# ScalarE copies one tile of scores in four to SBUF, and VectorE takes that tile's maxima from the copy

### Which function is being tuned?

```python
h = tokens(x)                                  # patches @ W + b, plus a position table
q, k, v = heads(norm(h) @ Wq.T + bq), ...      # [4, 12, 3136, 16]
scores = einsum("bhid,bhjd->bhij", q, k) / sqrt(16)
scores = scores + chebyshev_bias(alphas)       # of i and j, one [3136, 3136] plane per head
probs = softmax(scores, axis=-1)
h = h + einsum("bhij,bhjd->bhid", probs, v)    # heads put side by side
h = h + quantised_ffn(norm(h))                 # 192 -> 768, gelu, 768 -> 192, rounded to 16 levels
```

### Which lines change?

In every step the first tile (index 0 modulo 4) is copied by ScalarE from its PSUM bank to one of three buffers of 128 x 448 FP32 in SBUF (`copied`). The bank is then free for TensorE (`s_copied`). VectorE reduces tiles 1, 2 and 3 from PSUM as before, and behind them tile 0 from the copy (`copy_read`). ScalarE's copy stands ahead of the step's first exponential; in the seventh tile of queries it stands where the tile falls.

```diff
+    EVERY = PER_STEP
+    COPIES = MAXES // EVERY
+    CB = 3
...
+        copied = sb("copied", [128, CB, TILE], FP32)
...
-                pe.wait_ge(s_read, base + (t + 1))
+                if t >= SB and by_copy(t - SB):
+                    pe.wait_ge(s_copied, n * COPIES + ((t - SB) // EVERY + 1))
+                else:
+                    pe.wait_ge(s_read, n * PLAIN + (plain_before(t - SB) + 1 + SB if t >= SB else t + 1))
...
+            def copy_scores(g, n, t):
+                i = t // EVERY
+                act.wait_ge(copy_read, n * COPIES + (i + 1))
+                act.wait_ge(s_full, n * MAXES + (t + 1))
+                nc.scalar.copy(copied[:, (first_bank[g] + i) % CB, :], s_ps[:, (first_bank[g] + t) % SB, 0:TILE]).then_inc(s_copied, 1)
...
                         act.wait_ge(pv_done, n * STEPS + (step + 1))
                         for r in range(PAIRS):
+                            copies(tiles[0:2] if r == 0 else tiles[2:3])
                             act.wait_ge(st_full, n * (PAIRS * STEPS) + (PAIRS * step + r + 1))
                             nc.scalar.activation(P[:, (g + step) % PB, r, :, :], st_ps[:, r, :, 0:TILE], ACT.Exp).then_inc(p_done, 1)
+                        copies(tiles[3:])
...
                 for t in ts:
+                    if by_copy(t):
+                        continue
                     k, r, m, e = of_tile(t)
                     dve.wait_ge(s_full, n * MAXES + (t + 1))
                     nc.vector.reduce_max(tile_max[:, e, r, k, m:m + 1], s_ps[:, (first_bank[g] + t) % SB, 0:TILE], axis=AX.X).then_inc(s_read, 1)
+                    if by_copy(t + 1):
+                        i = t // EVERY
+                        k, r, m, e = of_tile(i * EVERY)
+                        dve.wait_ge(s_copied, n * COPIES + (i + 1))
+                        nc.vector.reduce_max(tile_max[:, e, r, k, m:m + 1], copied[:, (first_bank[g] + i) % CB, :], axis=AX.X).then_inc(copy_read, 1)
```

More of the change, by code:

```diff
@@ L604, in attention_phase @@
     LEAD = CHUNKS * PER_STEP
+    EVERY = PER_STEP
+    COPIES = MAXES // EVERY
+    CB = 3
     assert MAXES % SB == 1 and STEPS % PB == 1 and GROUPS == SB == PB
+    assert COPIES % CB == 1 and CB == GROUPS and LEAD % EVERY == 0
     first_bank = [(g - 1) % SB for g in range(GROUPS)]
@@ L639, in attention_phase @@
             sem("a_" + n) for n in ("s_full", "s_read", "max_done", "neg_done", "hi_done", "lo_done"))
+        s_copied, copy_read = sem("a_s_copied"), sem("a_copy_read")
         turned, rows_done, shift_in = (sem("a_" + n) for n in ("turned", "rows_done", "shift_in"))
@@ L665, in of_tile, with by_copy, plain_before, step_tiles @@
             return (*divmod(j, PAIRS), m, e)
+        def by_copy(t):
+            return t % EVERY == 0
+        def plain_before(t):
+            return t - -(-t // EVERY)
+        PLAIN = plain_before(MAXES)
+        def step_tiles(it, k, left):
+            if it < TILES - 1:
+                step = it * CHUNKS + k
+                return False, range(LEAD + PER_STEP * step, LEAD + PER_STEP * (step + 1)) if left else range(0)
+            return True, range(LEAD * (k - 2) // (CHUNKS - 2), LEAD * (k - 1) // (CHUNKS - 2)) if left == 2 and k >= 2 else range(0)
         @block.sync
@@ L723, in _, with score_max @@
         def _(pe):
-            def score_max(g, base, t):
+            def score_max(g, n, t):
                 k, r, m, e = of_tile(t)
                 at = slice(e * HALF_ROWS, e * HALF_ROWS + MAX_ROWS)
-                pe.wait_ge(s_read, base + (t + 1))
+                if t >= SB and by_copy(t - SB):
+                    pe.wait_ge(s_copied, n * COPIES + ((t - SB) // EVERY + 1))
+                else:
+                    pe.wait_ge(s_read, n * PLAIN + (plain_before(t - SB) + 1 + SB if t >= SB else t + 1))
                 nc.tensor.matmul(s_ps[:, (first_bank[g] + t) % SB, 0:TILE], A[g][at, r, 0, k * CHUNK:(k + 1) * CHUNK],
@@ L774, in body @@
                         last = it == TILES - 1
[L775 to L780, removed]
+                        further, tiles = step_tiles(it, k, left)
+                        mg, mn = (nng, n + 1) if further else (ng, n)
                         ready = n * (PAIRS * STEPS) + (PAIRS * step + 1)
@@ L785, in body @@
                         for t in tiles[0:2]:
-                            score_max(mg, base, t)
+                            score_max(mg, mn, t)
                         pe.wait_ge(p_done, ready)
@@ L822, in context @@
                 nc.scalar.copy(ctx_sb[:], o_ps[:, 0:TILE]).then_inc(o_copied, 1)
+            def copy_scores(g, n, t):
[3 more added lines that the diff above has]
+                nc.scalar.copy(copied[:, (first_bank[g] + i) % CB, :], s_ps[:, (first_bank[g] + t) % SB, 0:TILE]).then_inc(s_copied, 1)
             def body(b, g, n, left):
+                ng, nng = (g + 1) % GROUPS, (g + 2) % GROUPS
                 for it in range(TILES):
@@ L827, in body, with copies @@
                         step = it * CHUNKS + k
+                        further, tiles = step_tiles(it, k, left)
+                        mg, mn = (nng, n + 1) if further else (ng, n)
+                        def copies(part):
+                            for t in part:
+                                if by_copy(t):
+                                    copy_scores(mg, mn, t)
                         act.wait_ge(pv_done, n * STEPS + (step + 1))
                         for r in range(PAIRS):
+                            copies(tiles[0:2] if r == 0 else tiles[2:3])
                             act.wait_ge(st_full, n * (PAIRS * STEPS) + (PAIRS * step + r + 1))
                             nc.scalar.activation(P[:, (g + step) % PB, r, :, :], st_ps[:, r, :, 0:TILE], ACT.Exp).then_inc(p_done, 1)
+                        copies(tiles[3:])
                         if it and k == 0:
@@ L834, in body, with first @@
                 context(n, TILES - 1)
-            groups(act, lambda: None, body)
+            def first():
+                for t in range(0, LEAD, EVERY):
+                    copy_scores(1, 0, t)
+            groups(act, first, body)
         @block.vector
@@ L842, in _ @@
             dve.sem_inc(max_done, 1)
+            dve.sem_inc(copy_read, CB)
             for g in range(GROUPS):
@@ L857, in tiles @@
                     nc.vector.reduce_max(tile_max[:, e, r, k, m:m + 1], s_ps[:, (first_bank[g] + t) % SB, 0:TILE], axis=AX.X).then_inc(s_read, 1)
+                    if by_copy(t + 1):
[3 more added lines that the diff above has]
+                        nc.vector.reduce_max(tile_max[:, e, r, k, m:m + 1], copied[:, (first_bank[g] + i) % CB, :], axis=AX.X).then_inc(copy_read, 1)
                 if ts[-1] == MAXES - 1:
-                    dve.wait_ge(s_read, n * MAXES + (MAXES + SB))
+                    dve.wait_ge(s_read, n * PLAIN + (PLAIN + SB))
+                    dve.wait_ge(copy_read, n * COPIES + (COPIES + CB))
                     nc.vector.reduce_max(row_max[:].rearrange("p e r c -> p (e r c)"), tile_max[:].rearrange("p e r c m -> p (e r c) m"),
```

### What did one profiled run look like?

One profiled execution on the slowest core, in us unless ns is written; L12 is line 12 of the kernel. 1 busy time (PEld: TensorE's weight loads), 2 busy tenths in 40 slices (PEclk: granted clock), 3 DMA queues, 4 the chain that ended last, 5 costly groups with the idle time before them and its releaser, 6 DMA issues. The chain is left out here.

```text
span 6143.1 us, 131700 instructions
## 1 busy us (share of the span) xinstructions
PE 5723.1 (93%) x44912; PEld 2051.9 (33%) x44912; DVE 5203.4 (85%) x9698; ACT 4041.7 (66%) x4877; POOL 194.9 (3%) x151
## 2 busy tenths in 40 slices
PE   7899867999999999999999999999999999999666
PEld 5322212333333333333333333333333333311344
DVE  4577757999999999999999999999999999800488
ACT  3211102777777777777777777777777777799367
POOL 2100000000000000000000000000000000000221
PEclk9655556999999999999999999999999999999878
DMA  6511134002020020030300301103002000000521
GB/s 162 130 46 51 48 64 65 6 6 43 5 33 17 5 44 6 5 43 6 42 6 6 42 6 23 27 5 43 6 5 43 6 5 6 6 6 6 169 58 40
DMA packets 183348, 205.68 MB, mean 33 GB/s; under 512 B 52641, under 2 KB 172132, under 8 KB 182692
## 3 DMA queue, kind: packets, MB, share of 16 engines
q1 hardware_dynamic: 169768, 188.13, 15.3%
q10 hardware_dynamic: 12992, 9.64, 0.6%
HBM read 117.87 MB, written 79.23 MB: 32 GB/s over the span
## 5 line engine op out<-in xcount | busy, mean ns | idle before, releaser
L857 DVE TENSOR_REDUCE tile_max<-s_ps 128x1 f32<-128x448 f32 x7700 | 4263.0, 616 | 183.8 <-PE s_ps L729 127.7
L831 ACT ACTIVATE P<-st_ps 128x896 f32<-128x896 f32 x4200 | 3624.4, 915 | 1180.3 <-PE st_ps L734 1175.0
L734 PE MATMUL st_ps<-A,B 64*128 64x448 bf16 x16800 | 2323.0, 350 | 23.9 <-issue 8.6
L729 PE MATMUL s_ps<-B,A 63*128 63x448 bf16 x7700 | 2104.2, 360 | 108.4 <-DMA B<-kb_scratch 82.0
L743 PE MATMUL o_ps<-P,V 128*17 128x448 f32 x16800 | 1987.4, 545 | 0.7 <-ACT P L831 0.7
L729 PEld LDWEIGHTS s_ps<-B,A 63*128 63x128 bf16 x7700 | 547.0, 93 | 2184.1 <-DVE tile_max L857 1862.0
L734 PEld LDWEIGHTS st_ps<-A,B 64*128 64x128 bf16 x16800 | 939.8, 95 | 633.8 <-ACT P L831 252.5
L471 DVE TENSOR_REDUCE tile_max<-s_ps 128x1 f32<-128x448 f32 x700 | 410.5, 620 | 163.2 <-PE s_ps L355 146.7
L743 PEld LDWEIGHTS o_ps<-P,V 128*17 128x17 f32 x16800 | 279.1, 95 | 464.5 <-issue 433.8
L1083 DVE RECIPROCAL rec<-c_ps 112x48 f32<-112x48 f32 x28 | 12.5, 448 | 410.3 <-PE c_ps L1026 409.8
L355 PE MATMUL s_ps<-B,A 63*128 63x448 bf16 x700 | 272.7, 550 | 64.8 <-DVE tile_max L471 64.7
(11 more groups left out here) (123 smaller groups left out, 1673.9 us busy)
## 6 DMA issues: line engine op xcount, KB each, us to landing
qk_scratch<-parts SPq DMA_DIRECT2D x84, 336.0 KB, 2.5
A<-qk_scratch SPq DMA_DIRECT2D x144, 196.0 KB, 14.9
B<-qk_scratch SPq DMA_DIRECT2D x144, 196.0 KB, 17.1
ctx_scratch<-ctx_sb SPq DMA_DIRECT2D x84, 224.0 KB, 1.9
cx<-ctx_scratch SPq DMA_DIRECT2D x28, 672.0 KB, 5.3
v_scratch<-v_sb SPq DMA_DIRECT2D x28, 357.0 KB, 4.1
V<-v_scratch SPq DMA_DIRECT2D x12, 816.0 KB, 30.5
pe_sb<-in_pe SPq DMA_DIRECT2D x28, 336.0 KB, 4.6
```

Source lines behind the costliest of these rows:

```text
L729: nc.tensor.matmul(s_ps[:, (first_bank[g] + t) % SB, 0:TILE], A[g][at, r, 0, k * CHUNK:(k + 1) * CHUNK], B[g][at, r, 0, m * TILE:(m + 1) * ...
L734: return nc.tensor.matmul(st_ps[:, r, e, 0:TILE], B[g][at, r, s, k * CHUNK:(k + 1) * CHUNK], A[g][at, r, s, it * TILE:(it + 1) * TILE], st ...
L831: nc.scalar.activation(P[:, (g + step) % PB, r, :, :], st_ps[:, r, :, 0:TILE], ACT.Exp).then_inc(p_done, 1)
L857: nc.vector.reduce_max(tile_max[:, e, r, k, m:m + 1], s_ps[:, (first_bank[g] + t) % SB, 0:TILE], axis=AX.X).then_inc(s_read, 1)
```

### What were the times without the change?

| | |
|---|---|
| time, median of 3 runs | 6151.28 us (6146.85 to 6152.48) |
| time of the profiled execution | 6144.89 us |
| its span | 6143.1 us |
| TensorE busy | 5723.1 us (93%) |
| VectorE busy | 5203.4 us (85%) |
| ScalarE busy | 4041.7 us (66%) |
| VectorE, maxima of tiles, 7700 | 4263.0 us busy, 616 ns each |
| ScalarE, exponentials, 4200 | 3624.4 us busy, 915 ns each |
| TensorE granted clock from 1000 to 5650 us | 0.99 to 1.00 of full |

### Did it help?

The edit saved 1.6% of the run time.

The changed kernel took 6054.83 us (median; 6042.86 to 6063.32), the kernel before 6151.61 us beside it: a ratio of 0.9843, 95% interval 0.9823 to 0.9862. The profiled executions differ by 95.2 us (span 6143.1 before, 6047.9 after).

The account below looks back on a forecast made before the run. The prediction took VectorE, with four reductions per step, as the bound: about 0.04 us saved over 1925 steps gives 77 us, less 10 us for the seventh tile of queries, hence 6084 us, range 6025 to 6175 us.

Parts of the forecast that it names:

- VectorE sets the pace: Where the change acts, VectorE was said to take 23 tiles without a gap in 12.90 us, 2.23 us per four.
- The 0.74 us that TensorE's weight load for the next maxima stands: Idle time of TensorE until a tile has been read, 0.74 us, given as support for VectorE being the limit.
- The read from SBUF saves about 0.04 us: VectorE's reduction of the copied tile was to overlap its neighbours better and last few ns less, gaining about 0.04 us.
- The overlap of 0.09 us: Two neighbouring VectorE instructions reading SBUF were taken to overlap by 0.09 us, against 0.058 us for tiles from PSUM.
- buys nothing while VectorE is full: ScalarE's copy frees the PSUM bank without VectorE, sparing TensorE one wait; the claimed gain from this was nothing.
- The copy fits into ScalarE's 0.52 us of idle time: ScalarE's added 534 ns copy was to fall into 0.52 us of standing, delaying the exponentials by about 0.1 us at most.
- The prediction's way to a slower kernel: ScalarE's 2.26 us plus 0.05 us of unhidden handover sets a 2.31 us step, near 6270 us; chance of slower 0.27.
- 10 us off for the seventh tile of queries: There some copies stand behind both exponentials and hold a bank longer; 10 us was taken off the gain.

### Why the prediction's number held and its mechanism did not

The main cause of the measured 97 us: the step was a loop through one PSUM bank, and ScalarE leaves that bank sooner than VectorE did. The four tiles of a step (0 to 3) go round three banks, so tile 3 can be written only when tile 0 has been read; behind tile 3 stand the values and the next tile 0 in TensorE's one order. Either reader starts about 0.40 us behind the start of tile 0's matmul. VectorE needs 0.62 us for it, ScalarE's copy 0.53 us. Tile 3 goes 1.08 us behind tile 0 before and 0.98 us after, and the plain step (no copy of `ctx` in it) falls by the same amount, from 2.247 to 2.153 us. Shortening that one read by other means does the same: with VectorE reading only half of tile 0 and no copy at all, the step was 2.121 us and the time 5938.0 us; with VectorE reading only half of tile 2, which is the same relief outside the loop, the step stayed at 2.247 us.

Point by point:

- "VectorE sets the pace", taking its tiles without a gap: wrong, and this is the step that failed. It was read from a joined row, 23 tiles in 12.90 us, and from an average distance of 0.558 us. The single starts of VectorE in a plain step lie 0.53, 0.53, 0.54 and 0.64 us apart; the fourth distance is a wait for tile 0, hidden because it is little longer than the read itself. VectorE needs at most 2.12 us, not 2.23: with ScalarE copying only half of tile 0 it did four full reads in steps of 2.121 us. The 0.74 us that TensorE's weight load for the next maxima stands, read as a wait for VectorE, were no sign of it either: the same 0.74 us stand there in every run, also at a step of 2.121 us, while the matmuls of the values run.
- The read from SBUF saves about 0.04 us: wrong. With only the source of tile 0 moved to SBUF the kernel took 6144.25 us against 6150.54 (ratio 0.9978 to 1.0021), and the next read began 0.53 us later, as behind a read from PSUM. The overlap of 0.09 us was taken from another kind of instruction, `TENSOR_SCALAR` on 1344 columns, and the 0.058 us against it is an average that holds the hidden wait: where the data is ready, reductions from PSUM of 0.61 us start 0.53 us apart, an overlap of 0.08 us.
- The bank freed by ScalarE "buys nothing while VectorE is full": wrong, since VectorE was not full; this is the whole gain. The Trainium skill, VectorE: DVE Perf Modes, gives ScalarE in the same table of the TRN2 errata 172 cycles on PSUM at 1.2 GHz; for 448 columns I estimate 517 ns by it, and 592 ns for VectorE. By that rule the trace agrees in sign and roughly in size: 0.53 against 0.62 us.
- The copy fits into ScalarE's 0.52 us of idle time and the exponentials come at most 0.1 us later: held for a plain step. The exponentials began 0.82 us behind tile 0 after and 0.79 us before.
- The prediction's way to a slower kernel, in which ScalarE sets a step of 2.31 us: it did not come about, and ScalarE does not set the step of 2.153 us either, though its records leave hardly an idle moment. The copy begins 0.39 us behind tile 0, as soon as VectorE's read did in the kernel before when it waited for that tile (0.40 us), so it is tile 0 that it waits for. It follows the second exponential by 0.92 us, and elsewhere in the changed kernel a copy follows an exponential by 0.82 us:

```profile
2569.47 0.92 ACT L869 ACTIVATE P<-st_ps 128x896 f32<-128x896 f32 x1 [0.22 <-PE st_ps L760]
...
2570.29 0.53 ACT L850 COPY copied<-s_ps 128x448 f32<-128x448 f32 x1
```

With 0.43 us from the copy to the first exponential and 0.81 us to the second, ScalarE needs at most 0.43 + 0.81 + 0.82 = 2.06 us.

- 10 us off for the seventh tile of queries: right in sign, too small, and not the only loss. At 0.094 us in each of 1925 steps the gain would be 181 us. In ten groups the first six tiles of queries fell from 338.6 to 328.2 us a group where 14.1 were to be had, and the seventh rose from 61.4 to 61.8 us. Three reasons can be read. In the last two groups with maxima (from 4526 us on, some 300 steps) the step of the changed kernel is 2.230 us:

```profile
4701.20 0.93 ACT L869 ACTIVATE P<-st_ps 128x896 f32<-128x896 f32 x1
...
4701.72 0.36 PE L755 MATMUL s_ps<-B,A 63*128 63x448 bf16 x2
...
4702.19 0.53 ACT L850 COPY copied<-s_ps 128x448 f32<-128x448 f32 x1
...
4702.78 0.09 PEld L755 LDWEIGHTS s_ps<-B,A 63*128 63x128 bf16 x1 [0.19 <-ACT copied L850]
...
4703.95 0.36 PE L755 MATMUL s_ps<-B,A 63*128 63x448 bf16 x2
```

There the copy begins 0.47 us behind its tile instead of 0.39, tile 3 goes 1.06 us behind tile 0 instead of 0.98, and the step is 0.077 us longer: the loop once more, and about 23 of the lost microseconds. ScalarE stands idle for some 0.06 us ahead of the copy. These groups' code stands outside the kernel's loop over the images, and ScalarE's wait for the tile (line 849) is an instruction of its own there; whether this is why the copy begins later was not tried.

In a step in which ScalarE also copies `ctx`, the copy of tile 0 waits behind it:

```profile
2410.72 0.36 PE L755 MATMUL s_ps<-B,A 63*128 63x448 bf16 x2
...
2411.00 0.55 ACT L844 COPY ctx_sb<-o_ps 128x448 f32<-128x448 f32 x1
...
2411.41 0.57 ACT L850 COPY copied<-s_ps 128x448 f32<-128x448 f32 x1
...
2412.04 0.09 PEld L755 LDWEIGHTS s_ps<-B,A 63*128 63x128 bf16 x1 [0.45 <-ACT copied L850]
```

This is the changed kernel's timeline; the copy starts 0.69 us behind its tile instead of 0.39, and the weights of tile 3 are loaded 1.32 us behind tile 0 instead of 0.98. Such steps take 2.44 us, and the step behind each is longer too, some 18 us in all. In the seventh tile of queries, five-tile steps shift the copied tile away from the first place, and the loop closes through VectorE again. The changed kernel there:

```profile
2571.47 0.36 PE L755 MATMUL s_ps<-B,A 63*128 63x448 bf16 x2
...
2571.90 0.53 ACT L850 COPY copied<-s_ps 128x448 f32<-128x448 f32 x1 [0.26 <-PE s_ps L755]
...
2572.54 0.09 PEld L755 LDWEIGHTS s_ps<-B,A 63*128 63x128 bf16 x1 [0.21 <-DVE tile_max L903]
...
2573.71 0.36 PE L755 MATMUL s_ps<-B,A 63*128 63x448 bf16 x2
```

Here the second tile of the step is the copied one; the last waits for VectorE to have read the first, and the step is 2.24 us long as before the change. This is read from one step; in all, the seventh tile rose by 0.4 us a group where some 2.4 us were to be had, some 27 us in ten groups. How much of that comes from copies behind both exponentials, the prediction's reason, was not separated, and that the copied tile should always be the first of its step was not tried. Another 5 us were lost ahead of the first exponential (at 1021.9 us instead of 1016.7); their cause was not looked for.

So it was luck that 6084 us came out near 6055: two errors met, a gain of 0.04 us a step from a cause that is not there, in place of 0.094 us from the one that was set aside, of which about half was given back.

### What carries over to other kernels?

A row that joins many instructions "without a gap" does not prove that the engine is full: compare the starts one by one, and where one distance in the period is longer than the others, ask what that instruction waited for. Here records of 0.62 us that overlap by 0.08 us hid a wait of 0.11 us. Where a few buffers go round between two engines, walk the loop (write, read, release, next write, and all that stands behind it in the writer's order) and add it up; if the sum is the period, only a shorter link of that loop helps. To test it cheaply, halve one read inside the loop and one outside it.

### What did the runs show that I had not expected?

A `TENSOR_REDUCE` of 128x448 FP32 took as long from SBUF as from PSUM: 618 and 614 ns in one run, with starts 0.53 us apart either way. ScalarE's copy of the same tile out of PSUM took 0.53 us against VectorE's 0.62 us, and both began about 0.40 us behind the start of the matmul that wrote it. TensorE's own stream for a step is 2.121 us in two different kernels, one with half of tile 0 reduced and one with half of it copied: there the weights of tile 3 are loaded 0.12 and 0.17 us ahead of its matmul. The loop showed within one run, too: where the copy of the changed kernel began 0.08 us later, in its last two groups, the step was 0.077 us longer.
